# Eight adjacency buffers, copies of nodes in the last rounds, one over std at the projection's eviction, centred rows by VectorE for the last 24 tiles

## The chip, the cores and the metric

The kernel runs on one core of a Trainium2 chip. The metric is the time of one execution on the device in microseconds (us). A core has TensorE (PE, matrix products), VectorE (DVE), ScalarE (ACT), GpSimd (POOL) and SyncE (SP, which here only issues transfers), each with its own queue of instructions, and 16 DMA engines that move data between DRAM and the on-chip memory SBUF. PE writes its results to PSUM. The engines run side by side and meet at semaphores.

## What is computed

A graph attention layer with a residual: 6144 nodes of 512 features, 8 heads of 64, and a 6144 x 6144 adjacency matrix of int32 that is nearly empty (a few edges per row, more in the first rows).

```python
h = jnp.maximum(_layernorm(x, axis=-1), 0.0)        # eps 1e-5
h = jnp.einsum('ni,hif->hnf', h, W)
s1 = jnp.einsum('hnf,hf->hn', h, a1)
s2 = jnp.einsum('hnf,hf->hn', h, a2)
scores = jax.nn.leaky_relu(s1[:, :, None] + s2[:, None, :], negative_slope=0.2)
scores = jnp.where(adj[None] > 0, scores, NEG_BIG)
att = jax.nn.softmax(scores, axis=-1)
out = jnp.einsum('hnm,hmf->hnf', att, h)             # heads side by side
x = x + jax.nn.elu(out)
```

## The kernel before, in words

Nodes are worked on in 48 tiles of 128 rows. There are two large stages. `project_and_scan` runs 48 rounds t, one per node tile, and beside them scans the first 30 tiles of the adjacency matrix for edges. `attend_edges` then gathers the projected rows of the neighbours from a DRAM table, sums them with their weights and scans the remaining 18 adjacency tiles.

**Projection of tile t.** SP loads the 128 rows (`x_rows`, six buffers, L548). VectorE takes the statistics (L562, three rounds ahead), GpSimd makes from them the sum of squares (`spread`), ACT the standard deviation (L640), VectorE its reciprocal `rstd` (L567), GpSimd the shift -mean times rstd (`offset`). ACT writes the normalised and rectified rows in one activation with scale `rstd` and bias `shift` (`norm`, L647). PE transposes them (L690), ACT copies the transposed tile from PSUM (L654), PE multiplies it with W and with the folded score vectors (L698, L699), and ACT evicts the three results (`h_out`: L661, L662, L663). SP stores the tile's rows in the DRAM table (L545), and GpSimd adds them to a running sum of all nodes (L749).

**Scan of an adjacency tile.** A tile is 128 x 6144 int32 and is loaded as two halves of 1.5 MB; half i belongs to tile i // 2. SP loads a half into one of the buffers `adj_rows` (`load_adj`, L241). ACT squares and packs it to bytes (`pack`, L253), VectorE searches the packed bytes for the largest entries (L263, L274) and sorts the found places. Three of the buffers are kept for the whole program, the others lie in space of `nodes`, which the second stage uses for the gathered rows. `buffer_of(i)` gives the buffer of half i, `occupant(i)` the half that lay there before; `load_adj` waits until that one is packed. With six buffers load i waits for pack i - 6. The projection needs halves 0 to 59; halves 60 to 62 are the first of the second stage and are loaded ahead into the three lasting buffers.

**Order.** Each engine's order is written out by hand. ACT's round t is: copy of the transposed tile t, `norm(t + 1)`, first due pack, `h_out(t - 1)`, deviation of t + 3, second due pack. The packs of a tile are due in the round ahead of the one in which VectorE begins with it; `spread_over` shares VectorE's scan out evenly over the 48 rounds. So 19 rounds have no pack at all, most of them early, and the rounds from 33 to 45 have nearly all a pair; before tile 24 ten rounds have one, besides the four packs of round 0. SP's round t is: store of table rows t - 1, load of node tile t + 6, then the adjacency loads whose buffers are packed in this round. In the even rounds 2 to 22 SP also copies 256 rows of x to the output (L220, 11 copies of 512 KB), onto which the second stage adds its results; `add_x` of the second stage waits for them. All of these transfers are issued on one queue, SP's.

**Change-over.** After round 47 VectorE finishes the last tile's search and counts the edges (up to L493), all engines meet at a barrier, and the second stage begins with bounds, a mean row that is stored to the table, and the gathers (POOL, L904). The gathers wait for all table stores and for the mean row.

Of the kernel before, what the change touches and what calls it, by code (L numbers as in the profile page):

```python
# [20 lines left out]
I32 = mybir.dt.int32  # L21
# [4 lines left out]
P = 128  # L26
N = 6144
D = 512
H = 8
# [22 lines left out]
KEPT = 4  # L52
PACK = 4
# [139 lines left out]
def buffer_of(i):  # L193

    return i % 6 if i < 2 * EARLY else (i - 2 * EARLY) % 3
# [38 lines left out]
def load_adj(sp, sb, adj, i):  # L234

    u, t = buffer_of(i), i // 2
    if occupant(i) is not None:
        sp.wait_ge(sb["checked"], occupant(i) + 1)
        if occupant(i) < 2:
            sp.wait_ge(sb["keyed"], 1)  # L240
# [255 lines left out]
def project_and_scan(nc, sb, x, adj, table, out):  # L496
# [16 lines left out]
    with ExitStack() as ctx:  # L513
# [11 lines left out]
        squares, std, rstd, scaled, shift = (buf(n, [P, TILES]) for n in ("squares", "std", "rstd", "scaled", "shift"))  # L525
# [7 lines left out]
        rstd_done, scaled_done, shift_done, norm_done = sem("rstd_done"), sem("scaled_done"), sem("shift_done"), sem("norm_done")  # L533
# [4 lines left out]
        block = ctx.enter_context(nc.Block())  # L538

        @block.sync  # L540
        def _(sp):
            for t in range(TILES):
# [3 lines left out]
                if t + XB < TILES:  # L546
                    sp.wait_ge(norm_done, t + 1)
                    sp.dma_start(x_rows[:, t % XB], x[(t + XB) * P:(t + XB + 1) * P]).then_inc(x_loaded[t % XB], 16)  # L548
                for i in range(6, 2 * EARLY + 3):
                    if act_round[occupant(i)] == t:  # L550
# [7 lines left out]
        def _(dve):  # L558
# [54 lines left out]
            scale(0)  # L613
            scale(1)
            for t in range(TILES):
                moments(t + 3)
                scale(t + 2)
# [18 lines left out]
        def _(act):  # L636
# [19 lines left out]
            def h_out(t):  # L656
# [4 lines left out]
                nc.scalar.activation(h_rows[:, t % HB, 0:HF], psH[:, t % 2], ACT.Copy)  # L661
                nc.scalar.activation(sb["s12"][:, :, t], psS[:, t % 2, 0:2 * H].rearrange("p (a h) -> p a h", a=2), ACT.Copy)  # L662
                nc.scalar.activation(h_rows[:, t % HB, HF:TABLE], psS[:, t % 2, H:2 * H], ACT.Copy).then_inc(h_copied, 1)  # L663
# [19 lines left out]
        def _(pe):  # L683
            def turn(t):
                if t < TILES:
                    pe.wait_ge(norm_done, t + 1)
# [25 lines left out]
        def _(pool):  # L712
# [11 lines left out]
            def spread(t):  # L724
# [5 lines left out]
                pool.wait_ge(moment_step, 4 * t + 2)  # L730
# [932 lines left out]
```

## Time and profile before

| | |
|---|---|
| time, median of 3 runs | 774.64 us (771.16 to 776.15) |
| the profiled execution | 777.28 us, of which the span is 775.6 us |
| busy in the span: PE, DVE | 575.2 us (74%), 651.3 us (84%) |
| busy in the span: ACT, POOL | 477.7 us (62%), 422.4 us (54%) |
| moved by DMA | 269.50 MB, mean 347 GB/s |
| granted clock of PE, mean | 0.852 |

Busy time is that in which an engine executes; the span runs from the first instruction to the last. A share over the whole span is an average of stages with different limits, so the stage in question is read by itself: the projection lies from about 20 to 340 us.

### The profile page before, as it was taken

What the parts mean: (1) busy time and instruction counts of PE and PEld (TensorE: products, weight loads), DVE (VectorE), ACT (ScalarE), POOL (GpSimd) and SP (SyncE); (2) the same over time, 40 slices, a digit from 0 to 9 for tenths busy, and PEclk for the clock granted to TensorE, in tenths of its full rate; (3) what the DMA queues carried; (4) which work ended last, traced back from release to release, by engine and by line L of the source; (5) the groups of instructions that cost most, each with busy time, mean ns of one, the idle gap of its engine ahead of it and who ended that gap; (6) DMA issues with size and microseconds to landing.
All of it is one profiled execution on the core that took longest, in us unless ns stands there. A gap on an engine that the chain in (4) does not pass through costs nothing.

```text
span 775.6 us, 9118 instructions
## 1 busy us (share of the span) xinstructions
PE 575.2 (74%) x2184; PEld 408.2 (53%) x2184; DVE 651.3 (84%) x1966; ACT 477.7 (62%) x763; POOL 422.4 (54%) x805
## 2 busy tenths in 40 slices
PE   0479798898888788683767868685777659988672
PEld 0245454554444445353556657474656448776561
DVE  4659979899976776775879999999989988999983
ACT  0678977799898989925645666675655223334322
POOL 6634434353333332227766457657756876788850
PEclk9989899999888888875769888877788879999986
DMA  9999999999999999917999999999999887999994
GB/s 287 420 380 388 402 358 382 411 385 419 421 417 391 422 419 419 423 69 229 399 406 417 410 407 398 399 393 407 402 393 354 216 219 176 229 245 281 307 243 157
DMA packets 62395, 269.50 MB, mean 347 GB/s; under 512 B 12050, under 2 KB 12050, under 8 KB 49876
## 3 DMA queue, kind: packets, MB, share of 16 engines
q1 hardware_dynamic: 33520, 185.81, 59.5%
q0 software_dynamic: 25824, 77.31, 32.8%
q10 hardware_dynamic: 2996, 5.77, 2.0%
q8 instruction: 19, 0.31, 0.2%
q14 instruction: 36, 0.29, 0.1%
HBM read 243.49 MB, written 31.13 MB: 354 GB/s over the span
## 4 chain that ended last, share of the span: by engine, by line
DVE 21%; DMA 11%; POOL 10%; issue 8%; ACT 3%; PE 2%; DVEq 0%; ACTq 0%; POOLq 0%
DVE nodes L1156 9%; DMA nodes<-table,list_column 9%; POOL nodes L909 5%; POOL nodes L904 4%; DVE agg L1168 3%; DVE places L274 2%; ACT result L970 2%; DMA nodes<-table,column 2%; ACT result L972 2%; DVE best L263 1%; DVE to_row L1132 1%; DMA out_dram<-result 1%; DVE result L1176 1%; DVE owner L1097 0%; PE psC L1315 0%
## 5 line engine op out<-in xcount | busy, mean ns | idle before, releaser
L698 PE MATMUL psH<-sb_W,normedT 128*128 128x512 f32 x384 | 231.7, 695 | 0.0
L253 ACT ACTIVATE packed<-adj_rows,eight 128x3072 uint8<-128x3072 int32 x66 | 188.7, 2860 | 0.8
L904 POOL DMA_INDIRECT nodes<-table,column x138 | 137.4, 995 | 68.3 <-issue 39.9
L749 POOL TENSOR_TENSOR nodes<-nodes 128x520 f32<-128x520 f32 x47 | 60.9, 1296 | 154.2 <-ACT nodes L663 154.2
L1331 PE MATMUL psP<-nodes,ident 128*128 128x256 f32 x276 | 105.5, 471 | 50.4 <-issue 43.8
L909 POOL DMA_INDIRECT nodes<-table,list_column x109 | 110.1, 1010 | 57.7 <-issue 29.9
L1156 DVE TENSOR_TENSOR nodes<-nodes,psW 128x2048 f32<-128x2048 f32 (+4 forms) x66 | 138.7, 2141 | 0.0
L699 PEld LDWEIGHTS psS<-sb_Wa,normedT 128*128 128x128 f32 x384 | 80.5, 210 | 107.1 <-issue 107.1
L274 DVE FIND_INDEX8 places<-best,packed 128x8 uint32<-128x96 f32 (+6 forms) x240 | 109.9, 466 | 0.0
L263 DVE MAX8 best<-packed 128x8 f32<-128x96 f32 (+6 forms) x240 | 102.7, 459 | 6.4 <-ACT packed L253 6.4
L1332 PE MATMUL psP<-nodes,ident 128*128 128x264 f32 x276 | 102.1, 458 | 0.0
L1331 PEld LDWEIGHTS psP<-nodes,ident 128*128 128x128 f32 x276 | 61.6, 235 | 65.0 <-issue 49.8
L690 PE MATMUL psT<-ident,normed 128*128 128x128 f32 x192 | 35.7, 316 | 74.9 <-ACT normed L647 74.9
L253 ACT ACTIVATE packed<-nodes,eight 128x3072 uint8<-128x3072 int32 x30 | 86.4, 2881 | 0.1
L970 ACT ACTIVATE result<-agg 128x1024 f32<-128x1024 f32 (+1 forms) x29 | 26.4, 909 | 84.3 <-DVE agg L1168 78.4
L1338 PE MATMUL psP<-nodes,to_row 128*128 128x256 f32 x218 | 72.1, 415 | 8.0 <-DVE nodes L1156 8.0
L1332 PEld LDWEIGHTS psP<-nodes,ident 128*128 128x128 f32 x276 | 64.7, 234 | 12.6
L1339 PE MATMUL psP<-nodes,to_row 128*128 128x264 f32 x218 | 71.3, 411 | 0.0
L698 PEld LDWEIGHTS psH<-sb_W,normedT 128*128 128x128 f32 x384 | 66.1, 216 | 0.0
L690 PEld LDWEIGHTS psT<-ident,normed 128*128 128x128 f32 x192 | 24.5, 164 | 77.9 <-ACT normed L647 77.9
L699 PE MATMUL psS<-sb_Wa,normedT 128*128 128x16 f32 x384 | 60.0, 232 | 0.0
L1338 PEld LDWEIGHTS psP<-nodes,to_row 128*128 128x128 f32 x218 | 45.0, 210 | 20.0 <-DVE nodes L1156 11.6
(182 smaller groups left out, 882.6 us busy)
## 6 DMA issues: line engine op xcount, KB each, us to landing
adj_rows<-in_adj_dram SPq DMA_DIRECT2D x66, 1536.0 KB, 10.2
nodes<-in_adj_dram SPq DMA_DIRECT2D x30, 1536.0 KB, 12.7
table<-nodes SPq DMA_DIRECT2D x48, 260.0 KB, 8.8
sb_x_rows<-in_x_dram SPq DMA_DIRECT2D x48, 256.0 KB, 9.1
out_dram<-in_x_dram SPq DMA_DIRECT2D x11, 512.0 KB, 11.3
result<-in_x_dram POOLq DMA_DIRECT2D x11, 512.0 KB, 7.9
out_dram<-result ACTq DMA_DIRECT2D x11, 512.0 KB, 4.6
out_dram<-result POOLq DMA_DIRECT2D x6, 512.0 KB, 6.5
```

The costliest lines, as they stand in the source:

```text
L253: nc.scalar.activation(words.bitcast(mybir.dt.uint8), sb["adj_rows"][buffer_of(i)][:], ACT.Square, bias=sb["eight"][:], scale=-17.0, accum ...
L263: ins = nc.vector.max(sb["best"][:, t % 2, 8 * n:8 * n + 8], sb["packed"][:, t % 2, lo:hi])
L274: ins = nc.vector.max_index(sb["places"][:, t % 2, 8 * n:8 * n + 8], sb["best"][:, t % 2, 8 * n:8 * n + 8], sb["packed"][:, t % 2, lo:hi])
L698: nc.tensor.matmul(psH[:, t % 2], normedT[:, t % 2, kc], sb["W"][:, kc], start=(kc == 0), stop=(kc == KC - 1))
L699: mm = nc.tensor.matmul(psS[:, t % 2, 0:2 * H], normedT[:, t % 2, kc], sb["Wa"][:, kc], start=(kc == 0), stop=(kc == KC - 1))
L904: nc.gpsimd.indirect_dma_start(out=nodes[:, node_at[u] + i * w.direct + j], out_offset=None, in_=table, in_offset=bass.IndirectOffsetOnAxi ...
L909: nc.gpsimd.indirect_dma_start(out=nodes[:, node_at[u] + w.directs + q], out_offset=None, in_=table, in_offset=bass.IndirectOffsetOnAxis(a ...
L1156: nc.vector.tensor_tensor(rows, rows, psW[:, lo:hi].unsqueeze(3).to_broadcast([P, hi - lo, H, F]), ALU.mult).then_inc(weighted, 1)
L1331: nc.tensor.matmul(low, sb["ident"][:], nodes[:, n, 0:LOW], start=a, stop=False)
L1332: nc.tensor.matmul(high, sb["ident"][:], nodes[:, n, LOW:TABLE], start=a, stop=False)
L1338: nc.tensor.matmul(low, to_row[:, u % TURNS, r], nodes[:, n, 0:LOW], start=False, stop=z)
L1339: mm = nc.tensor.matmul(high, to_row[:, u % TURNS, r], nodes[:, n, LOW:TABLE], start=False, stop=z)
```

## The change

Four edits are made together.

1. Buffers: the halves use eight buffers up to half 55; the two new ones lie over `digits`, which is free after `keyed`. Halves 56 to 59 go to buffers 3 to 6, halves 60 to 62 to buffers 0 to 2 as before.
2. Copies: the eleven copies of x rows are issued three at a time in rounds 44, 45 and 46, and the last two in round 47.
3. One over the standard deviation: the rows are only centred and rectified before the product, and the three evictions multiply by `rstd`. The shift is -mean alone, so GpSimd's `offset` is gone and VectorE makes `rstd(t)` in round t instead of t - 2.
4. Centred rows: for tiles 24 to 47 VectorE writes them (`lift(t + 1)` in its round t), ACT's `norm` ends with tile 23.

```diff
+ON_ACT = TILES // 2
+BUFFERS = 8
+COPY_FROM = TILES - 4
 def buffer_of(i):
-    return i % 6 if i < 2 * EARLY else (i - 2 * EARLY) % 3
+    if i < 2 * EARLY - 4:
+        return i % BUFFERS
+    return 3 + i - (2 * EARLY - 4) if i < 2 * EARLY else (i - 2 * EARLY) % 3
...
                 if t + XB < TILES:
-                    sp.wait_ge(norm_done, t + 1)
+                    normed_by(sp, t)
...
-                if t % 2 == 0 and 1 <= t // 2 <= len(COPIED):
-                    copy_nodes(sp, sb, x, out, COPIED[t // 2 - 1])
+                for start in COPIED[max(0, t - COPY_FROM) * 3:max(0, t - COPY_FROM + 1) * 3]:
+                    copy_nodes(sp, sb, x, out, start)
...
+            def lift(t):
+
+                if ON_ACT <= t < TILES:
+                    dve.wait_ge(shift_done, t + 1)
+                    dve.wait_ge(transposed, t - 1)
+                    nc.vector.tensor_scalar(normed[:, t % 2], x_rows[:, t % XB], shift[:, t:t + 1], 0.0, ALU.add, ALU.max).then_inc(lifted, 1)
...
-                scale(t + 2)
+                scale(t)
+                lift(t + 1)
...
-                if t < TILES:
+                if t < ON_ACT:
                     act.wait_ge(shift_done, t + 1)
...
-                    nc.scalar.activation(normed[:, t % 2], x_rows[:, t % XB], ACT.Relu, bias=shift[:, t:t + 1],
-                                         scale=rstd[:, t:t + 1]).then_inc(norm_done, 1)
+                    nc.scalar.activation(normed[:, t % 2], x_rows[:, t % XB], ACT.Relu, bias=shift[:, t:t + 1]).then_inc(norm_done, 1)
...
-                nc.scalar.activation(h_rows[:, t % HB, 0:HF], psH[:, t % 2], ACT.Copy)
+                act.wait_ge(rstd_done, t + 1)
+                nc.scalar.activation(h_rows[:, t % HB, 0:HF], psH[:, t % 2], ACT.Copy, scale=rstd[:, t:t + 1])
...
+                nc.gpsimd.tensor_tensor(shift[:, t:t + 1], both[:, t, 1:2], minus_half[:], ALU.mult).then_inc(shift_done, 1)
```

The order of SP's transfers in rounds 40 to 47 shows where the last adjacency loads stand. `adj_rows0` to `adj_rows2` are the lasting buffers, `nodes` the lent ones, `sb_x_rows` node tiles, `table` the stores. Before, the adjacency loads in this piece are halves 54 and 55, then 56 to 59, then 60 and 61 (62 follows a round later):

```order
L241 DMA adj_rows0<-in_adj_dram 128x3072
L241 DMA adj_rows1<-in_adj_dram 128x3072
L545 DMA table<-nodes 128x520
L548 DMA sb_x_rows<-in_x_dram 128x512
L241 DMA adj_rows2<-in_adj_dram 128x3072
L241 DMA nodes<-in_adj_dram 128x3072
L545 DMA table<-nodes 128x520
L241 DMA nodes<-in_adj_dram 128x3072 x2
L545 DMA table<-nodes 128x520
L241 DMA adj_rows0<-in_adj_dram 128x3072
L241 DMA adj_rows1<-in_adj_dram 128x3072
```

In the change the same places hold halves 60 and 61, then 56 and 62, then 57 and 58, and one round later 59, after which the copies (L225) come:

```order
L246 DMA adj_rows0<-in_adj_dram 128x3072
L246 DMA adj_rows1<-in_adj_dram 128x3072
L557 DMA table<-nodes 128x520
L560 DMA sb_x_rows<-in_x_dram 128x512
L246 DMA nodes<-in_adj_dram 128x3072
L246 DMA adj_rows2<-in_adj_dram 128x3072
L557 DMA table<-nodes 128x520
L246 DMA nodes<-in_adj_dram 128x3072 x2
L557 DMA table<-nodes 128x520
L246 DMA nodes<-in_adj_dram 128x3072
L557 DMA table<-nodes 128x520
L225 DMA out_0_dram<-in_x_dram 16x8192 x3
```

So half 59 has moved from the sixth load of these rounds to the seventh, with the second stage's three halves in front of it; up to half 55 every load stands two places earlier than before.

ACT's instructions of a late round, with the semaphores that each waits for (`normedT` is the copy of the transposed tile, `packed` a pack). Before:

```order
L654 ACTIVATE normedT<-psT 128x512 [waits projected,transposed]
L647 ACTIVATE normed<-sb_x_rows,shift,rstd 128x512 [waits transposed,shift_done]
L253 ACTIVATE packed,sums<-nodes,eight 128x3072 [waits checked,searched,adj_loaded4]
L661 ACTIVATE nodes<-psH 128x512 [waits added,table_stored0,projected]
L662 ACTIVATE s<-psS 128x2x8
L663 ACTIVATE nodes<-psS 128x8
```

And in the change:

```order
L671 ACTIVATE normedT<-psT 128x512 [waits projected,transposed]
L258 ACTIVATE packed,sums<-nodes,eight 128x3072 [waits checked,searched,adj_loaded6]
L679 ACTIVATE nodes<-psH,rstd 128x512 [waits added,rstd_done,table_stored0,projected]
L680 ACTIVATE s<-psS,rstd 128x2x8
L681 ACTIVATE nodes<-psS,rstd 128x8
L658 ACTIVATE std<-squares,eps 128x1 [waits squares_done]
```

The normalisation has left ACT's round, and the three evictions read `rstd` as a per-partition scale.

## Rows read from the trace of the kernel before

**Rows 1.** Page, part 2: 40 slices of 19.4 us, DMA share in tenths, GB/s.

```profile
DMA  9999999999999999917999999999999887999994
GB/s 287 420 380 388 402 358 382 411 385 419 421 417 391 422 419 419 423 69 229 399 406 417 410 407 398 399 393 407 402 393 354 216 219 176 229 245 281 307 243 157
```

**Rows 2.** Busy time by window: stretch, engines' busy us, PE clock, DMA share, GB/s.

```profile
core 0: us, PE busy (x) PEld busy (x) DVE busy (x) ACT busy (x) POOL busy (x), PEclk, DMA share, GB/s
40.00:170.00 130.00, 115.16 (x445) 67.84 (x446) 112.69 (x550) 105.33 (x180) 56.96 (x176) 0.92 0.98 384
180.00:320.00 140.00, 115.35 (x395) 66.59 (x394) 106.62 (x375) 129.38 (x182) 50.04 (x155) 0.84 1.01 416
328.00:350.00 22.00, 16.89 (x61) 11.02 (x61) 17.10 (x78) 7.36 (x22) 5.78 (x6) 0.74 0.25 94
```

**Rows 3.** Waits of ACT from 165 to 330 us: total, times, longest.

```profile
ACT nodes L661 <- PE psS L699: 9.4, 4, 2.6
```

**Rows 4.** SP's transfers by line and window: issue times, then issue to landing.

```profile
L241 SPq DMA_DIRECT2D nodes<-in_adj_dram x2: 328/380/431, 132.8 to 134.2; - x2
...
DMA to landing us min/median/max: 6.6/7.8/9.1
...
L241 SPq DMA_DIRECT2D adj_rows<-in_adj_dram x2: 328/379/430, 176.0 to 178.1; - x2
...
DMA to landing us min/median/max: 11.3/12.2/13.0
...
L241 SPq DMA_DIRECT2D nodes<-in_adj_dram x1: 328/328/328, 305.0 to 305.0; - x1
...
DMA to landing us min/median/max: 16.8/16.8/16.8
...
L220 SPq DMA_DIRECT2D out_dram<-in_x_dram x11: 522/522/654, 52.1 to 168.6; - x11
...
L545 SPq DMA_DIRECT2D table<-nodes x3: 332/344/344, 324.9 to 336.0; - x3
...
DMA to landing us min/median/max: 2.0/6.0/10.0
```

**Rows 5.** Timeline: start us, duration us, engine, line, operation, out<-in.

```profile
161.40 2.85 ACT L253 ACTIVATE packed<-nodes,eight 128x3072 uint8<-128x3072 int32 x1
...
324.69 2.98 ACT L253 ACTIVATE packed<-nodes,eight 128x3072 uint8<-128x3072 int32 x1
...
328.01 0.94 ACT L647 ACTIVATE normed<-sb_x_rows,shift,rstd 128x512 f32<-128x512 f32 x1
...
328.71 0.72 ACT L661 ACTIVATE nodes<-psH 128x512 f32<-128x512 f32 x1
...
339.05 0.28 DVE L493 CAST column<-nodes 128x228 uint32<-128x228 f32 x1
...
340.14 0.18 ACT L663 ACTIVATE nodes<-psS 128x8 f32<-128x8 f32 x1
...
347.89 1.30 POOL L904 DMA_INDIRECT nodes<-table,column  x1 [5.38 <-DMA table<-result]
```

**Rows 6.** Groups by line and shape: busy us, mean ns, idle before.

```profile
L253 ACT ACTIVATE packed<-adj_rows,eight 128x3072 uint8<-128x3072 int32 x66 | 188.7, 2860 | 0.8
L253 ACT ACTIVATE packed<-nodes,eight 128x3072 uint8<-128x3072 int32 x30 | 86.4, 2881 | 0.1
L647 ACT ACTIVATE normed<-sb_x_rows,shift,rstd 128x512 f32<-128x512 f32 x48 | 40.0, 833 | 0.1
...
L970 ACT ACTIVATE result<-agg 128x512 f32<-128x512 f32 x10 | 6.3, 627 | 12.7 <-DVE agg L1168 12.7
...
L945 ACT ACTIVATE owner<-edge_no,neg_centre 128x512 f32<-128x512 f32 x1 | 0.7, 722 | 0.0
...
L1097 DVE TENSOR_SCALAR owner<-owner,half_sq 128x512 f32<-128x512 f32 x1 | 0.5, 478 | 0.0
```

**Rows 7.** Page, part 6: transfers by line, count, KB each, median us to landing.

```profile
out_dram<-in_x_dram SPq DMA_DIRECT2D x11, 512.0 KB, 11.3
```

More of the change, by code:

```diff
@@ L238, in load_adj @@
         sp.wait_ge(sb["checked"], occupant(i) + 1)
-        if occupant(i) < 2:
-            sp.wait_ge(sb["keyed"], 1)
+    if occupant(i) is None and i >= 6 or occupant(i) in (0, 1):
+        sp.wait_ge(sb["keyed"], 1)
     sp.dma_start(sb["adj_rows"][u][:], adj[t * P:(t + 1) * P, i % 2 * HALF:(i % 2 + 1) * HALF]).then_inc(sb["adj_loaded"][u], 16)
@@ L524, in project_and_scan @@
         weight_of_gap, minus_half, eps = buf("weight_of_gap", [P, 1]), buf("minus_half", [P, 1]), buf("eps", [P, 1])
-        squares, std, rstd, scaled, shift = (buf(n, [P, TILES]) for n in ("squares", "std", "rstd", "scaled", "shift"))
+        squares, std, rstd, shift = (buf(n, [P, TILES]) for n in ("squares", "std", "rstd", "shift"))
         normed, normedT, h_rows = buf("normed", [P, 2, D]), buf("normedT", [P, 2, KC, P]), sb["h_rows"]
@@ L538, in project_and_scan, with normed_by @@
         block = ctx.enter_context(nc.Block())
+        def normed_by(engine, t):
+            if t < ON_ACT:
+                engine.wait_ge(norm_done, t + 1)
+            else:
+                engine.wait_ge(lifted, t - ON_ACT + 1)
         @block.sync
@@ L642, in norm @@
             def norm(t):
-                if t < TILES:
+                if t < ON_ACT:
                     act.wait_ge(shift_done, t + 1)
@@ L660, in h_out @@
                     act.wait_ge(added, t - HB + 1)
-                nc.scalar.activation(h_rows[:, t % HB, 0:HF], psH[:, t % 2], ACT.Copy)
-                nc.scalar.activation(sb["s12"][:, :, t], psS[:, t % 2, 0:2 * H].rearrange("p (a h) -> p a h", a=2), ACT.Copy)
-                nc.scalar.activation(h_rows[:, t % HB, HF:TABLE], psS[:, t % 2, H:2 * H], ACT.Copy).then_inc(h_copied, 1)
+                act.wait_ge(rstd_done, t + 1)
+                nc.scalar.activation(h_rows[:, t % HB, 0:HF], psH[:, t % 2], ACT.Copy, scale=rstd[:, t:t + 1])
+                nc.scalar.activation(sb["s12"][:, :, t], psS[:, t % 2, 0:2 * H].rearrange("p (a h) -> p a h", a=2), ACT.Copy, scale=rstd[:, t:t + 1])
+                nc.scalar.activation(h_rows[:, t % HB, HF:TABLE], psS[:, t % 2, H:2 * H], ACT.Copy, scale=rstd[:, t:t + 1]).then_inc(h_copied, 1)
             act.wait_ge(consts_set, 4)
@@ L685, in turn @@
                 if t < TILES:
-                    pe.wait_ge(norm_done, t + 1)
+                    normed_by(pe, t)
                     if t >= 2:
@@ L735, in spread @@
                 nc.gpsimd.tensor_tensor(squares[:, t:t + 1], both[:, t, 2:3], gap[:, t, 2:3], ALU.add).then_inc(squares_done, 1)
-            def offset(t):
-                if t >= TILES:
-                    return
-                pool.wait_ge(rstd_done, t + 1)
-                nc.gpsimd.tensor_tensor(scaled[:, t:t + 1], both[:, t, 1:2], rstd[:, t:t + 1], ALU.mult).then_inc(scaled_done, 1)
-                pool.wait_ge(scaled_done, t + 1)
-                nc.gpsimd.tensor_tensor(shift[:, t:t + 1], scaled[:, t:t + 1], minus_half[:], ALU.mult).then_inc(shift_done, 1)
             def add_up(t):
@@ L1608, in build @@
                 sb[f"adj_rows{k}"] = lent(HALF, I32)
+            for k in range(6, BUFFERS):
+                sb[f"adj_rows{k}"] = sb["digits"][:, (k - 6) * HALF:(k - 5) * HALF].bitcast(I32)
             for kind, v0, v1 in EARLY_KINDS:
@@ L1622, in build @@
             sb["copied"] = edges.enter_context(nc.semaphore("nodes_copied"))
-            sb["adj_loaded"] = [edges.enter_context(nc.semaphore(f"adj_loaded{u}")) for u in range(6)]
+            sb["adj_loaded"] = [edges.enter_context(nc.semaphore(f"adj_loaded{u}")) for u in range(BUFFERS)]
             with ExitStack() as scan:
@@ L1626, in build @@
                     sb[name] = scan.enter_context(nc.sbuf_tensor("sb_" + name, shape, dtype))
-                sb["adj_rows"] = [sb[f"adj_rows{k}"] for k in range(6)]
+                sb["adj_rows"] = [sb[f"adj_rows{k}"] for k in range(BUFFERS)]
                 sb["x_loaded"] = [scan.enter_context(nc.semaphore(f"x_loaded{u}")) for u in range(XB)]
```

9 lines of the change are left out of this document (2 added, 7 removed).

## Prediction

> **What bounds the kernel now.** I began with the slices of the page: the DMA line stands at 9 in every slice up to about 330 us, falls to 1 for one slice, and stands at 9 again to 580 us [rows 1]. So the program has two long stretches that move data without a pause, the projection with the scan of the first 30 adjacency tiles, and then the edge rounds, with a gap of some 20 us between them. The change touches the first stretch and the gap, so I cut the time there next. From 180 to 320 us the queues moved 416 GB/s at a DMA share of 1.01, from 40 to 170 us only 384 GB/s at 0.98, and in the gap 94 GB/s [rows 2]. In the same 140 us ScalarE (ACT) was busy for 129.38 us, VectorE for 106.62 and TensorE for 115.35 [rows 2]. Two things are full at once there, ACT and the DMA queue, and the question is which one is the limit once the other is relieved.
>
> The waits do not name DMA: ACT idled 0.8 us in all before 66 of the activations that read SP's adjacency loads and 0.1 us before the other 30 [rows 6], and 9.4 us between 165 and 330 us for TensorE [rows 3]. That is an answer about the past, since loads are issued well ahead. Call adjacency half tile number i "half i", its DMA "load i", and its activation at L253 "pack i"; the projection needs halves 0 to 59. Loads 22 and 23 were issued at 132.8 and 134.2 us and took 6.6 and 9.1 us to land, so load 22 was there at 139.4; pack 22 began at 161.40, 22 us later [rows 4, 5]. Load 59 was issued at 305.0, took 16.8 us, and landed at 321.8; pack 59 began at 324.69, only 2.9 us later [rows 4, 5]. The lead shrank from 22 us to 2.9 us over the late rounds: the queue was slower than ACT all that time and lived off its lead. A faster ACT finds the data missing.
>
> **What ACT wins.** The normalisation took 833 ns with two per-partition operands, scale and bias; a 128x512 activation with one such operand takes 722 ns, with none 627 [rows 6]. So one operand costs 95 to 111 ns. For tiles 0 to 23 the normalisation loses one: -0.1 us. For tiles 24 to 47 it leaves ACT: -0.83 us, or -0.70 from its start to the next start (328.01 to 328.71 [rows 5]). But each of the three evictions per tile, 48 tiles, gains one. No row has an eviction from PSUM with a pointer scale, so its price lies between nothing and the 111 ns of the nearest pair; I take 0.1 us, 0.3 per tile. The Trainium skill, ScalarE: Activation LUTs, section What ACT_TABLE_LOAD costs, gives about 93 ns for each pointer operand, which speaks against this edit; by it the three cost 13.4 us over 48 tiles, against 14.4 by my price. Net: rounds up to 23 are 0.2 us longer where ACT sets the pace (ten rounds with packs, +2 us by tile 24), later ones 0.4 us shorter (23 rounds, -9 us), and the 9.4 us of waits for TensorE can go, as VectorE's rows are there a round ahead. Without a limit on loads pack 59 would begin near 324.7 + 2 - 9 - 9 = 308 us.
>
> **What VectorE pays.** 24 instructions of one source and one per-partition operand, 128x512: the same shape took 478 ns [rows 6], 11.5 us in all. They stand ahead of the scan's instructions of their round. VectorE was busy 106.62 of 140 us, so they fit as long as a round is not under about 85% of its present length. The reciprocal is now asked for two rounds later, so VectorE no longer waits there for ACT; that wait held nobody else. What queues behind the new instruction if VectorE is late is the transpose of TensorE, and behind that ACT; over 160 to 205 us, where VectorE is fullest, I allow 0 to 2 us, and take 0. GpSimd loses two small instructions per tile and was far from full.
>
> **What the queue pays.** All these transfers stand in SP's one queue. The copies were 11 of 512 KB [rows 7], 5.77 MB or 13.9 us at 416 GB/s (1.26 us each), all issued between 52.1 and 168.6 us [rows 4]; from then on they delayed only what was queued behind them. Two more buffers put each load two places earlier: load 32 stands in the order where load 30 stood. Loads 60 to 62 must lie in the three lasting buffers, and in the new order they stand ahead of 56 to 59, where before they came last. So the last pack now waits for 63 loads, not 60: 3 x 1.573 MB = 11.3 us more at 416 GB/s.
>
> Now the landing of half 59. Loads 30 and 31 were issued at 176.0 and 178.1 and landed after 11.3 and 13.0 us, at 187.3 and 191.1 [rows 4, 5]. In the change loads 32 and 33 stand at those places. With no copies ahead they can land as fast as the pair 22 and 23 did, after 6.6 and 9.1 us: load 33 at 187.2. With no relief it is 191.1. ACT's 2 us of slower early rounds shift the issue; I take 190. From load 31 to load 59 the queue needed 321.8 - 191.1 = 130.7 us for 28 loads, with the node rows and table rows between them. The change has 29 loads from 33 to 59 (22 up to 55, three early ones, four more): 130.7 + 3.8 = 134.5 us. Half 59 lands at 190 + 134.5 = 324.5 us, with bounds 187.2 + 134.5 = 321.7 and 191.1 + 2 + 134.5 = 327.6. A second way gives the same: by the landing of half 59 the change moves 4.72 MB more and 5.77 MB less, -2.5 us; in the early stretch, where loads wait for free buffers, the copies' 5.77 MB are replaced by only two halves (3.15 MB), so the queue stands idle 6.3 us longer there: 321.8 + 3.8 = 325.6. I take 324.5, so pack 59 begins at 324.6, against 324.69 before: **nothing won**. What ACT gains is spent waiting for halves 56 to 59.
>
> The Trainium skill, DMA: Bandwidth & Descriptors, section Specifications, puts the HBM limit of a core at about 358 GB/s. The rows show 416 [rows 2], so the measurement decides. By the page three loads would cost 13.2 us and the copies 16.1, and the balance of the two would be -2.9 in place of -2.5 us.
>
> **The end of the stretch.** After pack 59 VectorE scans the last tile and counts, up to the cast at 339.05 + 0.28 us; that chain is unchanged. ACT and TensorE end at 340.14 + 0.18 [rows 5], behind a normalisation and four transposes that now are done earlier: -1 us, up to VectorE's end. The copies now go out behind load 59, three in each of rounds 44 to 46 and two in round 47, and tables 44 to 47 between them: 11 x 1.26 + 4 x 0.64 = 16.4 us from 324.5, so the queue is empty near 341. The last table store, issued near 338 to 340, lands 2.0 us after its turn (the fastest store of the tail [rows 4]), near 343. The gathers cannot start before 347.89 - 1 anyway, as they wait for the mean row [rows 5]. So the copies cost nothing here; the cover is 4 us. The edge rounds start with the same loads in the buffers and should run as before.
>
> **Sum.** Pack 59 -0.1, tail -1: about -1 us on the profiled execution's 777.28 (span 775.6), which stands 2.6 us over the median 774.64. On the median's scale 773.6; I say 774. The bounds of the landing (-2.9 to +2.9), of the tail (0 to -1.3) and of the copies (0 to +2) give 770 to 779 for this case.
>
> **Rivals.** *The loads do not bind.* If the eight buffers and the absent copies let the queue run at 416 GB/s from the start, the 125 MB up to half 59 (63 halves, 48 node tiles, 44 table rows, weights) need 301 us; then ACT decides at 308, and the kernel takes 774.6 - 16.4 - 1 = 757. For it: early packs wait for nothing and the queue had room, 384 against 416. Against it: room in the early stretch is no use without free buffers, and two halves are 7.6 us of lead, less than the 11.3 us of the three early loads. Half of it gives 766. *The copies hold the gathers.* Slower: the eleven copies stand ahead of the last table stores, and all gathers wait for these. At 1.26 us each they hide; the point where they decide is (346.9 - 2 - 2.6 - 324.5) / 11 = 1.6 us each. A copy reads and writes DRAM; at twice the price, 2.5 us, the stores land at 324.5 + 27.5 + 2.6 + 2 = 356.6, 9.7 us late: 783. For it: 384 GB/s in the stretch that held copies; against it: that deficit has buffer waits in it too. *The change does nothing at the place it aims at* is my forecast itself.
>
> **Chances.** Forecast 0.73, queue not binding 0.16, copies or a late VectorE 0.11. A per cent (7.7 us) is about what a measurement of this kernel can tell from no change. Of the first case all lies within it; of the second nearly all is beyond; of the third two thirds. So faster 0.15, same 0.77, slower 0.08. Range: the forecast's 770 to 779, widened to 765 and 780 to take in the half-way case and the mild end of the third.
>
> **What would show it.** Right: in the changed profile ACT waits for adjacency loads before the last four packs, some 10 us or more where it waited 0.8; pack 59 begins between 322 and 328; the waits for TensorE are gone; DMA stays near 416 GB/s to about 340 with the gap partly filled; evictions are 0.1 us longer. Wrong: pack 59 begins before 318, or the first gather after 350, or a normalised row by VectorE is what TensorE waits for round after round.

## The result: 4.6 us slower, most of it before the first gather

The change takes 778.94 us (median of 20 runs, 775.33 to 782.69) against 774.02 us of the kernel before in the same comparison (20 runs, 768.34 to 779.14). The ratio is 1.0059, with a 95% interval of 1.0041 to 1.0077: 4.6 us slower, less than 1%, and outside the noise. The forecast was 774.0 us, no change. Medians here and below are of all runs; the ratios, from which losses and gains in us are taken, leave out the few runs that stand over 1.5% above the fastest of their kernel (two lay at 866 and 877 us).

The profiled execution of the change took 779.08 us (span 777.3), so it stands for its median. Its windows, to be read beside [rows 2] (stretch, engines' busy us with their counts, granted clock of PE, DMA share, GB/s):

```profile
core 0: us, PE busy (x) PEld busy (x) DVE busy (x) ACT busy (x) POOL busy (x), PEclk, DMA share, GB/s
40.00:170.00 130.00, 111.98 (x441) 66.02 (x442) 113.39 (x553) 109.23 (x177) 53.27 (x154) 0.93 0.94 368
180.00:320.00 140.00, 106.44 (x400) 61.27 (x399) 116.99 (x411) 121.87 (x162) 49.93 (x134) 0.94 1.02 420
328.00:350.00 22.00, 15.79 (x59) 10.38 (x59) 17.69 (x79) 8.79 (x24) 6.27 (x6) 0.82 0.59 214
```

In the early stretch ACT became busier (105.33 to 109.23 us) and the queues moved less (384 to 368 GB/s): the copies, 5.77 MB or 44 GB/s over these 130 us, are gone, and the adjacency loads, with two more buffers, filled only part of the room. From 180 to 320 us ACT lost 7.5 us of work, VectorE gained 10.4, and the queues went as fast as before. In the gap the copies run, 214 GB/s for 94. The forms behind it, of the projection alone (busy us, mean ns of one, idle before):

```profile
L679 ACT ACTIVATE nodes<-psH,rstd 128x512 f32<-128x512 f32 x48 | 33.1, 690 | 27.2 <-PE psS L717 27.2
L665 ACT ACTIVATE normed<-sb_x_rows,shift 128x512 f32<-128x512 f32 x24 | 17.8, 743 | 0.0
L681 ACT ACTIVATE nodes<-psS,rstd 128x8 f32<-128x8 f32 x48 | 13.5, 282 | 0.0
L680 ACT ACTIVATE s<-psS,rstd 128x16 f32<-128x16 f32 x48 | 13.5, 280 | 0.0
L586 DVE TENSOR_SCALAR normed<-sb_x_rows,shift 128x512 f32<-128x512 f32 x24 | 11.8, 490 | 0.0
```

The parts have the prices forecast: 743 ns for the norm with one operand (833 with two [rows 6]), 490 ns for VectorE's row (478 for the same shape [rows 6]), and the dearer evictions, which the experiments price below. What ACT waited for from 165 to 330 us (total, times, longest), which answers [rows 3]:

```profile
ACT packed L258 <- DVE places L279: 6.2, 3, 4.8
ACT packed L258 <- issue: 4.8, 4, 2.2
ACT std L658 <- POOL squares L754: 4.8, 5, 1.8
ACT packed L258 <- DMA nodes<-in_adj_dram: 3.0, 3, 2.2
ACT nodes L679 <- PE psS L717: 0.6, 3, 0.2
```

The wait for TensorE is gone (9.4 to 0.6 us), as forecast. But ACT does not spend what it saved on waiting for adjacency loads (3.0 us, forecast 10 or more). It waits for VectorE's search, for GpSimd's squares, and in front of packs without a cause that the profile shows. Packs 57 and 59, with the wait in front of each, and the first gather:

```profile
317.72 2.85 ACT L258 ACTIVATE packed<-nodes,eight 128x3072 uint8<-128x3072 int32 x1 [2.19 <-DMA nodes<-in_adj_dram]
...
325.80 2.86 ACT L258 ACTIVATE packed<-nodes,eight 128x3072 uint8<-128x3072 int32 x1 [0.53 <-DMA nodes<-in_adj_dram]
...
347.43 1.31 POOL L912 DMA_INDIRECT nodes<-table,column  x1 [5.37 <-DMA table<-result]
```

Pack 59 begins at 325.80 us (forecast 324.6, and 324.69 in the trace of before [rows 5]), the first gather at 347.43 us (347.89 in that trace [rows 5]). By these two traces the projection has lost nothing. Yet the time says 4.6 us. The experiments settle that contradiction.

### The profile page after: what moved, and what is told of

Same layout as the page of the kernel before. It is cut to its first block, busy times and chain, and to the rows that moved or that the text cites. A ratio compares the mean times of both kernels' runs of the same rounds, so it can differ in the third digit from the quotient of the medians.

```text
span 777.3 us, 9118 instructions
## 1 busy us (share of the span) xinstructions
PE 567.7 (73%) x2184; PEld 405.5 (52%) x2184; DVE 661.2 (85%) x1990; ACT 472.3 (61%) x739; POOL 419.4 (54%) x757
## 3 DMA queue, kind: packets, MB, share of 16 engines
q10 hardware_dynamic: 2996, 5.77, 2.0%
## 4 chain that ended last, share of the span: by engine, by line
DVE 27%; DMA 10%; issue 7%; POOL 6%; ACT 4%; PE 1%; DVEq 0%; ACTq 0%
DVE nodes L1164 11%; DMA nodes<-table,list_column 8%; POOL nodes L917 4%; DVE places L279 3%; DVE agg L1176 3%; POOL nodes L912 2%; DVE best L268 2%; ACT result L978 2%; ACT result L980 2%; DVE to_row L1140 1%; DMA out_dram<-result 1%; DVE result L1184 1%; DVE owner L1105 1%; DVE infoC L300 1%; PE psC L1323 0%
## 5 line engine op out<-in xcount | busy, mean ns | idle before, releaser
L716 PE MATMUL psH<-sb_W,normedT 128*128 128x512 f32 x384 | 221.2, 667 | 16.4 <-ACT normedT L671 16.4
L258 ACT ACTIVATE packed<-adj_rows,eight 128x3072 uint8<-128x3072 int32 x57 | 162.6, 2852 | 4.0 <-issue 2.3
L1339 PE MATMUL psP<-nodes,ident 128*128 128x256 f32 x276 | 109.2, 485 | 49.1 <-issue 44.1
L717 PEld LDWEIGHTS psS<-sb_Wa,normedT 128*128 128x128 f32 x384 | 77.2, 201 | 100.3 <-issue 100.3
L258 ACT ACTIVATE packed<-nodes,eight 128x3072 uint8<-128x3072 int32 x39 | 111.8, 2867 | 10.8 <-DVE places L279 5.2
L1340 PE MATMUL psP<-nodes,ident 128*128 128x264 f32 x276 | 105.3, 470 | 0.0
L1339 PEld LDWEIGHTS psP<-nodes,ident 128*128 128x128 f32 x276 | 63.6, 243 | 64.4 <-issue 50.1
L1340 PEld LDWEIGHTS psP<-nodes,ident 128*128 128x128 f32 x276 | 66.7, 242 | 13.7
L716 PEld LDWEIGHTS psH<-sb_W,normedT 128*128 128x128 f32 x384 | 62.7, 205 | 18.6 <-ACT normedT L671 18.5
L717 PE MATMUL psS<-sb_Wa,normedT 128*128 128x16 f32 x384 | 57.8, 226 | 0.0
L574 DVE BATCH_NORM_STATS2 stats<-sb_x_rows 128x6 f32<-128x512 f32 x48 | 32.5, 682 | 28.5 <-DMA sb_x_rows<-in_x_dram 28.1
```

The costliest lines, as they stand in the source:

```text
L258: nc.scalar.activation(words.bitcast(mybir.dt.uint8), sb["adj_rows"][buffer_of(i)][:], ACT.Square, bias=sb["eight"][:], scale=-17.0, accum ...
L716: nc.tensor.matmul(psH[:, t % 2], normedT[:, t % 2, kc], sb["W"][:, kc], start=(kc == 0), stop=(kc == KC - 1))
L717: mm = nc.tensor.matmul(psS[:, t % 2, 0:2 * H], normedT[:, t % 2, kc], sb["Wa"][:, kc], start=(kc == 0), stop=(kc == KC - 1))
L1339: nc.tensor.matmul(low, sb["ident"][:], nodes[:, n, 0:LOW], start=a, stop=False)
L1340: nc.tensor.matmul(high, sb["ident"][:], nodes[:, n, LOW:TABLE], start=a, stop=False)
```

## Experiment 1: where do the two kernels differ, by several traces of each

Nothing is edited; kernels of before and of the change are profiled again.

> The kernel before once more, unchanged, to see how far one profiled execution stands for it. The profile of before was an execution of 777.28 us, 3 us over its median. If that execution was typical in its stages, this one again has pack 59 at 324 to 325, the first gather at 347 to 348 and 427 to 428 us from there to the end. If the stages vary by themselves from one execution to the next, pack 59 or the length of the edge rounds moves by 2 us or more without any edit. Ratio of the times 1.000, within 0.3%.

> The kernel before, for a third trace of it. The first two had the first gather at 347.89 and 341.87, and 427.7 and 427.1 us from there to the end. Loss in the projection: first gather at 341 to 345. Loss in the edge rounds: first gather at 345 to 348.

> The kernel before for a fourth trace, read as before_3: first gather at 341 to 345 if the loss lies in the projection, at 345 to 348 if it lies behind.

> The change once more, unchanged, for a second trace of it. If the loss lies in the projection (ScalarE paced by dearer evictions), the first gather comes again at 346 to 349, later than in the mean of several executions of before, and the edge rounds behind it take as long as those of before within 1 us on the mean. If it lies behind the first gather, the first gathers of both kernels agree and the edge rounds of the change are 3 to 5 us longer.

> The change for a third trace, read as after_2: loss in the projection puts the first gather at 346 to 349, loss in the edge rounds puts it where before has it.

Read from the timelines (start of tile 24's first eviction, of pack 59 and of the first gather; then from there to the end of the span):

| trace | tile 24 evicted | pack 59 | first gather | to the end | time |
|---|---|---|---|---|---|
| before, as profiled first | 182.0 | 324.7 | 347.9 | 427.7 | 777.28 |
| before_again | 180.4 | 321.2 | 341.9 | 427.1 | 770.60 |
| before_3 | 181.1 | 323.6 | 346.8 | 428.4 | 776.77 |
| before_4 | 177.0 | 317.7 | 338.4 | 429.0 | 769.00 |
| the change | 182.1 | 325.8 | 347.4 | 429.9 | 779.08 |
| after_2 | 184.2 | 326.0 | 347.7 | 427.6 | 777.07 |
| after_3 | 182.8 | 324.1 | 346.1 | 428.7 | 776.62 |

The edge rounds take the same time: 428.1 us on the mean of four, 428.7 on the mean of three. Pack 59 comes at 321.8 on the mean of before and at 325.3 in the change, the first gather at 343.7 and 347.1: 3.3 to 3.5 us, most of the loss. And 2.9 us of it (180.1 against 183.0) are there when tile 24 is evicted, by which time VectorE has made three of its 24 rows (the first begins at 166.4 us in the change). Four traces against three, with 7 us between single ones of before, are thin evidence by themselves; the traces of experiment 2 make it firm.

The trace on which the forecast rests was the latest of four; in before_again pack 59 began 3.5 us earlier:

```profile
321.21 2.92 ACT L253 ACTIVATE packed<-nodes,eight 128x3072 uint8<-128x3072 int32 x1
```

The medians repeat (before_again against before: 1.0028, 0.9988 to 1.0069), but single executions of before lie 11 us apart (768.34 to 779.14), and the projection is where they differ: 7 us in pack 59, 1.9 us in the edge rounds. In the first trace three rounds of ACT between 207 and 290 us took 10.3 us each, with ACT waiting for TensorE [rows 3]; in before_again the same rounds took 7.87, 9.56 and 7.87. The windows of that stretch:

```profile
200.00:230.00 30.00, 24.14 (x84) 14.27 (x83) 23.67 (x83) 26.63 (x43) 12.46 (x39) 0.82 1.02 420
230.00:260.00 30.00, 26.76 (x92) 15.23 (x91) 19.96 (x67) 27.45 (x37) 9.62 (x29) 0.84 1.00 402
```

of the first trace of before, and of before_again:

```profile
200.00:230.00 30.00, 24.13 (x96) 14.12 (x94) 24.17 (x88) 28.23 (x47) 13.06 (x41) 0.94 1.02 419
230.00:260.00 30.00, 23.03 (x89) 13.44 (x88) 22.47 (x73) 30.00 (x37) 10.14 (x32) 0.94 1.02 421
```

TensorE was granted 0.82 and 0.84 in the first trace and 0.94 in the other, both means over its levels 1.2 and 2.4 GHz; it was busy 24.1 us in the first window of each and finished 84 matrix instructions in the one, 96 in the other. From 40 to 170 us, ahead of that, both traces had it busy 115 of 130 us at 0.92 and 0.93. ACT was busy 26.6 and 27.5 of 30 us in the one, 28.2 and 30.0 in the other. So where TensorE keeps up, ACT is nearly full there, and the 9.4 us of waits for TensorE, which the change was to remove, are 2.5 us in before_again (165 to 330 us, as above):

```profile
ACT nodes L661 <- PE psS L699: 2.5, 2, 1.5
```

before_3 (clock 0.92) was late too, so the clock is not the whole of the variation.

## Experiment 2: which edit costs

Parts of the change, alone or taken back. The first four ask about loads and copies:

> The change whole, but halves 56 to 59 stay in the rotation of eight buffers and loads 60 to 62 are issued behind load 59, as before. If the queue decides (my theory), the three early loads cost 3 x 3.8 = 11.3 us of the queue, half 59 lands near 314.5 instead of 325.8 us, ACT waits under 3 us for the last loads, pack 59 begins at 311 to 317, and the kernel is 8 to 10 us faster than the change: ratio to before 0.993 to 0.996 . If the loss of the change lies in the edge rounds instead (rival), the stretch ends earlier just the same but the total gains less than 5 us. If ACT's evictions or VectorE set the pace (rival), pack 59 begins after 321 us and the ratio stays at 1.004 or above.

> The change with the eleven copies back in the even rounds 2 to 22. By the queue theory they fill idle time of the early stretch for the most part (the queue was short of work by some 12 us before 170 us): pack 59 begins at 326 to 331, 0 to 5 us later than with the change, and the gap at 325 to 345 us is free of copies; ratio to before 1.005 to 1.012. If the late copies are what costs the change its 5 us, by holding the last table stores or by disturbing the start of the edge rounds (rival), this one is faster than the change: 0.998 to 1.003, with the first gather no earlier than in the change but the edge rounds 3 us or more shorter.

> The kernel before with only the eviction by one over std and the centred rows by VectorE; six buffers and early copies as before. By the queue theory half 59 lands 1 to 3 us earlier than before (idle moments of the queue in the late rounds close), pack 59 begins at 320 to 323, and the total is 1 to 4 us shorter: ratio 0.995 to 0.999. If ACT's three dearer evictions or VectorE's added work cost the change its time (rival), this one carries it alone: pack 59 after 325 us and ratio 1.003 to 1.008.

> The kernel before with only the eight buffers (and the new order of the last loads) and the late copies; normalisation and evictions as before. By the queue theory the landing of half 59 is set by the same 63 loads: 322 to 326 us, pack 59 at 324 to 328, and the time is that of the change: ratio 1.000 to 1.007. If ACT were what the late rounds wait for, this one would be slower than the change by 5 us or more, since ACT keeps its normalisations; if the edit of ACT and VectorE is what costs, it would be at 0.995 to 1.000.

The edits against the change:

```diff
 # order_kept: the loads in rising order, 60 to 62 last
-    if i < 2 * EARLY - 4:
-        return i % BUFFERS
-    return 3 + i - (2 * EARLY - 4) if i < 2 * EARLY else (i - 2 * EARLY) % 3
+    return i % BUFFERS if i < 2 * EARLY else (i - 2 * EARLY) % 3
 # copies_early: the copies back in even rounds 2 to 22
-for start in COPIED[max(0, t - COPY_FROM) * 3:max(0, t - COPY_FROM + 1) * 3]:
+if t % 2 == 0 and 1 <= t // 2 <= len(COPIED):
 # std_only: six buffers and early copies as before, 1/std and VectorE's rows as in the change
 # loads_only: eight buffers and late copies as in the change, norm and evictions as before
```

The three columns on the right are of one profiled execution each, whose own time stands before them; it can lie 5 us off the median, as in loads_only.

| kernel | median us (runs) | ratio to before (95%) | profiled us | tile 24 evicted | pack 59 | first gather |
|---|---|---|---|---|---|---|
| order_kept | 783.34 (6) | 1.0126 (1.0079 to 1.0173) | 786.87 | 183.8 | 323.1 | 350.8 |
| copies_early | 780.76 (8) | 1.0095 (1.0063 to 1.0127) | 779.81 | 183.3 | 327.9 | 349.5 |
| std_only | 778.80 (12) | 1.0066 (1.0031 to 1.0101) | 779.20 | 183.0 | 323.7 | 345.4 |
| loads_only | 774.79 (12) | 1.0018 (0.9982 to 1.0055) | 769.65 | 178.8 | 320.3 | 342.0 |

The buffers and the late copies alone change nothing that is clear of noise; 1/std with VectorE's rows alone has the whole loss. So the queue theory missed two of its four expectations, order_kept (0.993 to 0.996) and std_only (0.995 to 0.999), and both came out on the side of its rival. With the copies early and the three loads in front of half 59, both delays stand ahead of pack 59 (327.9), and it costs 2.8 us more than the change (1.0095 for 1.0059): the late copies make up for the early loads, no more.

order_kept takes the three early loads out of the way of half 59, which by the forecast's account should have won 11.3 us. Its half landed at 314.0 us, 11.8 us earlier than in the change, as that account has it. But pack 59 came only 2.7 us earlier (323.1 for 325.8), 9.0 us behind its half: the queue no longer bound, and ACT could not use it. Afterwards the bill came. With the loads 60 to 62 and the copies together behind half 59, the last store of the table landed at 349.7 us (345.3 in the change), and the first gather came at 350.8. That is the rival of the gathers held by copies, real once the three loads stand there too: the mean row was sent off at 342.3 us, and the first gather followed 8.5 us later, where in the change it followed 2.1 us later. (Its edge rounds took 434.3 us as well; I did not follow that.)

The next three split the part that costs:

> The change, with its three evictions of a tile without the factor 1/std, so the division by the deviation is left out of what is computed; everything else is as in the change. Theory A (ScalarE paces the first half): in the change a round of two evictions and two packs took 7.83 us against 7.64 before, since the three evictions together became 0.23 us dearer and the norm only 0.09 cheaper; everything up to 180 us is ScalarE's pace and what is loaded after that leaves the queue 3 us later. Then the round falls to 7.55 to 7.65, half 59 lands and is packed 3 to 4 us earlier than in the change (about 322), and the time is 775 to 776.5. Theory B (VectorE's centred rows come late, TensorE waits 20 us for them) and theory C (the loss arises in the edge rounds): the time stays at 778 to 780.

> The change, with all 48 centred rows by ScalarE and none by VectorE. Theory A: the first 24 tiles are as in the change, ScalarE's busy time in the second half rises by 24 x 0.74 = 18 us to about 149 of 150 us, DMA is the bound there or ScalarE just becomes it: 779 to 783. Theory B: TensorE's 20 us of waits for VectorE's rows go, and with them the loss: 773 to 776. Theory C: 778 to 780.

> The change, with VectorE making the centred rows of the first 24 tiles and ScalarE those of the last 24, the other way round. Theory A: ScalarE is relieved of 0.74 us a tile where it sets the pace, so the rounds there fall from 7.83 to 7.2 to 7.5 (VectorE was busy 113 of 130 us there, so it can take the 11.5 us, just), the DMA queues run dry less between 120 and 180 us, and the time is 771 to 776. Theory B: the late rows now also stand where ScalarE paces: 780 to 784. Theory C: 778 to 780.

```diff
 # plain_evict: evictions without the factor (the result isn't divided by the deviation)
-nc.scalar.activation(h_rows[:, t % HB, 0:HF], psH[:, t % 2], ACT.Copy, scale=rstd[:, t:t + 1])
+nc.scalar.activation(h_rows[:, t % HB, 0:HF], psH[:, t % 2], ACT.Copy)          # and the two of psS
 # no_lift: all centred rows by ACT
-ON_ACT = TILES // 2
+ON_ACT = TILES
 # lift_first: VectorE's rows are those of tiles 0 to 23, ACT's those of 24 to 47
-                if ON_ACT <= t < TILES:
+                if t < ON_DVE:                                                  # ON_DVE = TILES // 2
```

and the last two put the price on the kernel before, by itself, and confine it to the late tiles:

> The kernel before, with nothing changed but the three evictions of each tile: their factor 1.0 is read per partition from a column of ones. It costs the disputed price by itself. Theory A: 614 + 205 + 210 ns become about 690 + 280 + 285, 0.23 us a tile on ScalarE, which sets the pace in the first half: pack 59 comes 3 to 4 us later than in the second profile of before (321.2), the time is 777 to 779. If the price were hidden, or if the change lost its time by VectorE's rows or by the buffers: 773.5 to 775.

> The change, but tiles 0 to 23 by the scheme of before (ScalarE's norm with 1/std, plain evictions) and only tiles 24 to 47 by the new one (VectorE's rows, evictions with 1/std). Theory A in its narrow form (the price counts where ScalarE paces, up to 180 us, and is hidden behind DMA afterwards): 774 to 775.5, the whole loss is back. If the price is paid in the second half or at the last evictions as well: 776.5 to 778.

```diff
 # dear_evict, against the kernel before: a column of ones as the factor of the three evictions
-nc.scalar.activation(h_rows[:, t % HB, 0:HF], psH[:, t % 2], ACT.Copy)
+nc.scalar.activation(h_rows[:, t % HB, 0:HF], psH[:, t % 2], ACT.Copy, scale=one[:])   # and the two of psS
 # mixed, against the change: for t < 24 norm with rstd and shift * rstd, evictions plain
+by = rstd[:, t:t + 1] if t >= ON_ACT else 1.0
```

| kernel | median us (runs) | ratio to before (95%) | profiled us | tile 24 evicted | pack 59 | first gather |
|---|---|---|---|---|---|---|
| plain_evict | 774.17 (12) | 1.0001 (0.9969 to 1.0032) | 775.16 | 179.8 | 322.2 | 343.8 |
| no_lift | 779.64 (12) | 1.0072 (1.0037 to 1.0107) | 775.78 | 183.9 | 325.3 | 346.1 |
| lift_first | 775.02 (12) | 1.0018 (0.9984 to 1.0052) | 775.96 | 180.5 | 320.9 | 343.0 |
| dear_evict | 779.79 (11) | 1.0076 (1.0045 to 1.0107) | 779.79 | 183.6 | 326.7 | 347.7 |
| mixed | 775.61 (12) | 1.0023 (0.9996 to 1.0051) | 777.26 | 179.3 | 322.4 | 344.1 |

This settles the cause. Taking the factor from the three evictions gives back the whole loss (1.0001 for 1.0059), although plain_evict still waits for `rstd` ahead of them: it is the factor that costs, and not the wait. Putting a factor of one on them, with no other edit, costs the kernel before 5.9 us (1.0076). ACT's evictions in before_again:

```profile
141.42 0.65 ACT L661 ACTIVATE nodes<-psH 128x512 f32<-128x512 f32 x1
141.90 0.25 ACT L662 ACTIVATE s<-psS 128x16 f32<-128x16 f32 x1
141.96 0.25 ACT L663 ACTIVATE nodes<-psS 128x8 f32<-128x8 f32 x1
142.02 0.38 ACT L640 ACTIVATE std<-squares,eps 128x1 f32<-128x1 f32 x1
```

and in dear_evict:

```profile
143.72 0.73 ACT L661 ACTIVATE nodes<-psH,one 128x512 f32<-128x512 f32 x1
144.29 0.32 ACT L662 ACTIVATE s<-psS,one 128x16 f32<-128x16 f32 x1
144.45 0.33 ACT L663 ACTIVATE nodes<-psS,one 128x8 f32<-128x8 f32 x1
144.60 0.36 ACT L640 ACTIVATE std<-squares,eps 128x1 f32<-128x1 f32 x1
```

From the first eviction to what follows the third it is 0.60 us and 0.88 us: 0.28 us for three operands, 93 ns each. (The lengths overlap; the starts tell the pace.) The Trainium skill, ScalarE: Activation LUTs, section What ACT_TABLE_LOAD costs, gives about 93 ns for a pointer operand; the trace agrees, for a source in PSUM too. A round of ACT that waits for nothing and has two packs took 7.64 us in before_again, 7.92 in dear_evict (+0.28) and 7.83 in the change (+0.28, less 0.09 for the cheaper norm). In dear_evict 48 x 0.28 = 13.4 us were added to ACT and 5.9 reached the end.

mixed shows where: with the old scheme for tiles 0 to 23, 2.8 of the 4.6 us are back (1.0023), although the late tiles keep their dear evictions; the rest is within its interval. lift_first shows it from the other side: VectorE's 24 rows, moved to the early tiles, win 3.2 us (1.0018). In no_lift they are not there at all, and the time is that of the change within its interval: where the change put them, they are worth nothing that these runs can tell. (TensorE waits 19.8 us for VectorE's rows in the change; that this costs nothing net follows from the same pair.)

All the traces together show the way from the eviction to the end. Eight have a factor on the early evictions and all early rows by ACT (three of the change, order_kept, copies_early, std_only, no_lift, dear_evict): tile 24 is evicted at 182.1 to 184.2 us. Seven have plain early evictions and ACT's rows (four of before, loads_only, plain_evict, mixed): 177.0 to 182.0, on the mean 3.6 us earlier. Behind that the queue decides. In all ten traces with the new load order whose loads are recorded, half 59 landed 133.0 to 134.4 us after half 33, and pack 59 began 0.02 us after that landing, whoever made the late rows. What differs is when half 33 landed: 191.1 to 192.9 us in the change and 190.8 in no_lift, but 188.3 in plain_evict, 188.5 in mixed and 186.3 in loads_only. So a delay of ACT before tile 24 passes to the loads and from there to the end, and what ACT saves or pays on late tiles meets the queue.

## Experiment 3: a version for both

Both use the change's buffers and copies and plain evictions. VectorE makes whole normalised rows of some tiles in one instruction with two per-partition operands, and the maximum with zero is taken where ACT evicts the transposed tile, where it is free (604 and 606 ns with it, 614 in the first trace of before).

> A version that might beat both: buffers, load order and late copies of the change, plain evictions, and every third tile (16 of 48) made by VectorE with both factors in one instruction (x times 1/std plus the shift); the maximum with zero is done for all tiles where ScalarE evicts the transposed rows, at no cost. ScalarE loses 16 x 0.82 = 13 us of work, VectorE gains 16 x 0.48 = 8 us. Theory A: the rounds of the first half shorten by 0.2 to 0.3 us a tile, the loads start earlier: 769 to 772. If DMA or VectorE decides there already: 774 to 776.

> The same, with VectorE making every second tile of the first 24 (12 tiles) and none after. Theory A: the relief where ScalarE paces is 12 x 0.82 = 10 us in 24 tiles, so 769 to 772, no worse than every third tile over all 48. If VectorE (busy 113 of 130 us there) becomes the pace: 774 to 777.

```diff
+LIFTED = tuple(range(1, TILES // 2, 2))          # lift_half; lift_third: tuple(range(1, TILES, 3))
+nc.vector.tensor_scalar(normed[:, t % 2], x_rows[:, t % XB], rstd[:, t:t + 1], shift[:, t:t + 1], ALU.mult, ALU.add)
-nc.scalar.activation(normedT[:, t % 2], psT[:, t % 2], ACT.Copy)
+nc.scalar.activation(normedT[:, t % 2], psT[:, t % 2], ACT.Relu)
```

lift_third took 776.86 us (12 runs, ratio 1.0058, 1.0030 to 1.0085), lift_half 772.22 us (12 runs, ratio 0.9998, 0.9971 to 1.0025). Both lie above the 769 to 772 us expected. Still, lift_half is better than the change (its 778.94) and equal to the kernel before; nothing here beats that. Its window suggests why the relief ends there (the profiled execution, 768.04 us, is the fastest of its twelve):

```profile
120.00:180.00 60.00, 54.43 (x224) 31.90 (x224) 59.86 (x284) 52.45 (x83) 30.00 (x92) 1.00 1.00 386
```

VectorE is busy 59.86 of 60 us (56.47 in before_again). ACT's relief has probably made VectorE the pace; that is argued, since the DMA share stands at 1.00 as well. And VectorE's row was dearer than the 0.48 us expected: 721 ns on the mean in lift_half, 844 in lift_third, nearly ACT's 828. Most rows took 0.52 to 0.55 us; each that took over 0.6 us overlaps GpSimd's addition to the running sum, as here in lift_half:

```profile
91.56 1.29 POOL L768 TENSOR_TENSOR nodes<-nodes 128x520 f32<-128x520 f32 x1 [2.56 <-ACT nodes L682]
91.78 1.35 DVE L585 TENSOR_SCALAR normed<-sb_x_rows,rstd,shift 128x512 f32<-128x512 f32 x1
...
103.67 0.53 DVE L585 TENSOR_SCALAR normed<-sb_x_rows,rstd,shift 128x512 f32<-128x512 f32 x1
```

Rows on VectorE in the second half, as in lift_third, again won nothing; where its 4.5 us over before (1.0058) arise was not followed.

## Why the prediction was wrong, step by step

**The prices were right.** 0.1 us for each operand (0.28 for three), 478 ns for VectorE's row (490), early rounds 0.2 us longer (0.19), +2 us by tile 24 (+2.9 on the means). The buffers and copies as such are worth nothing, as forecast: loads_only 1.0018. The late copies hide behind the mean row in the change; in the faster loads_only the last table store, behind them, landed at 340.9 us and held the first gather (341.95) for about 0.8 us, an estimate from the 2.1 us between the sending of the mean row (339.05) and the gather in the change.

**The landing was nearly right too.** Half 33 landed at 191.8 (forecast 190, bound 193.1 with ACT's delay), half 59 at 325.8 (forecast 324.5), pack 59 began at 325.8, 326.0 and 324.1 in three traces (forecast 324.6). The 134.5 us forecast from half 33 to half 59 were 133.0 to 134.0, and pack 59 began as its half landed: in the last stretch the queue is the limit, as forecast.

**The step that failed is "pack 59 begins at 324.6, against 324.69 before: nothing won", and with it the sum.** 324.69 was one execution, 2.6 us over the median, and I carried the 2.6 us over to the changed kernel when I put the sum "on the median's scale". That is right if the excess lies in a part that the change leaves alone. It lay in the very stretch that the change re-times: four traces of before have pack 59 at 317.7 to 324.7. Against their mean, 321.8, my own 324.6 is a loss of 2.8 us, and the forecast would have been 776 or so; measured, pack 59 lost 3.5 us on the means. The time lies in the range of 765 to 780, but the slow case in it was a different one (copies, or a late row by VectorE). The waits for TensorE that were to go (9.4 us) were 2.5 us in before_again.

**Behind it stands a wrong bound: "the queue was slower than ACT all that time and lived off its lead".** That holds from about 180 us on (in the change the DMA share is 1.02 from 180 to 320 us, 0.89 from 120 to 180). Before that ACT set the pace (in before_again halves 12 to 24 lay landed for 18 to 25 us before their packs), and a load leaves when ACT has packed its predecessor in the buffer. So each delay of ACT there moves every later load; in before_4 ACT reached tile 24 5 us sooner than in the first trace, and half 59 landed at 316.1 us rather than at 321.8, on the same queue. The 2 us that I had worked out were real, and I set them off against the copies' absence ("can land as fast as the pair 22 and 23 did"). In loads_only half 33 did land that early, at 186.3, and yet the whole was worth nothing: what the absent copies win at half 33 goes to the three loads in front of half 59. So the 2 us remained as a loss. I charged the evictions and should have looked for what hides them: in the rounds with packs before tile 24, where ACT waits for nothing, nothing did.

**What ACT saved on late tiles did vanish, but not into waits for halves 56 to 59.** These took 3.0 us. ACT waited besides for VectorE's search (6.2), for squares (4.8, of which 3.4 behind x rows that landed late) and in unexplained gaps (4.8). Not all of that is new: before_again waits 8.3 us in the same window, 4.1 of it ahead of pack 52, where the change waits 4.8. order_kept removes the wait for the halves and wins 2.7 us, not 11.

**The chain behind pack 59** kept its length: 21.7 us on the mean to the first gather against 21.9, a gain of 0.2 us where the sum had 1. The edge rounds ran as before.

## To carry to other kernels

Take an operand's price seriously where the engine has no idle time in front of it: 93 ns on three small instructions per tile is 4 to 6 us here, and a larger saving in a later stretch, where the transfer queue is full (share 1.02 from 180 to 320 us), does not pay it back. Before costing a change from one profile, ask whether that execution is typical in the stretch concerned: if it is slower than the median, find out which stage holds the excess, and subtract it there, not from the total.

## What the runs showed of the hardware

GpSimd's small instructions become five times slower while VectorE makes the keys: in all 18 traces those on 128x1 that begin beside a keys' instruction already under way take 1.04 to 1.19 us, the others 0.19 on the median. In the change VectorE starts on them 1 us sooner, since two reciprocals no longer stand in front:

```profile
25.50 4.64 DVE L593 SCALAR_TENSOR_TENSOR keys<-adj_rows,nodes 128x1024 f32<-128x1024 int32 x4
```

GpSimd's statistics of the third tile then meet them:

```profile
25.47 0.19 POOL L750 TENSOR_TENSOR gap<-gap 128x1 f32<-128x1 f32 x1
25.74 1.04 POOL L752 TENSOR_TENSOR gap<-gap,weight_of_gap 128x1 f32<-128x1 f32 x1
26.86 1.06 POOL L754 TENSOR_TENSOR squares<-both,gap 128x1 f32<-128x1 f32 x1
```

The same instructions took 0.19 us for the two tiles before; one instruction of the keys takes 4.64 / 4 = 1.16 us. ACT's deviation of tile 2, which stands ahead of its first norm, waits 2.38 us for them, and the first transposed tile comes 1.6 us later than in before_again (30.06 against 28.46). plain_evict has the same late start (30.13) and no loss in time, so it seems to be absorbed. It goes the other way too: VectorE's row of experiment 3 takes 1.35 us beside GpSimd's addition and 0.53 without it.

The kernel's projection varies by 7 us between executions of the same program, and its edge rounds by 2. With TensorE at a granted clock of 0.83, two of the three rounds that it delays are 2.4 to 2.5 us longer and one 0.8; but before_3 was late at 0.92, and what sets the rest of the variation stays open.
